# Opening stage of a cross-attention kernel anew: image tokens' keys and values row by row of the weights, in nine accumulators

**Trace summary.** How to read it: one execution, slowest core, us unless ns; L and a number is a source line. 1 busy time by engine, 2 the same in 40 slices (tenths; PEclk the granted TensorE clock), 3 DMA queues, 4 the chain that set the end, 5 groups by cost and what they waited for, 6 DMA issues and landing times.

```text
span 2082.7 us, 51860 instructions
## 1 busy us (share of the span) xinstructions
PE 2040.6 (98%) x16888; PEld 1899.3 (91%) x16888; DVE 1182.9 (57%) x2624; ACT 1233.0 (59%) x4079; POOL 694.4 (33%) x1462
## 2 busy tenths in 40 slices
PE   6899999999999999999999999999999999999999
PEld 6799999989999989999989999989999999899999
DVE  7655655555665555565556665556555556633333
ACT  6366666666666666666666666666666666511110
POOL 4333333333333333333333333333333333323332
PEclk9999999999999999999999999999999999999999
DMA  8577777767777767777767777777777777666665
GB/s 272 121 117 123 123 123 120 120 115 122 123 123 122 120 115 120 123 123 120 119 101 115 113 118 120 120 120 120 120 119 120 120 119 134 174 218 222 220 223 192
DMA packets 165224, 284.75 MB, mean 137 GB/s; under 512 B 13984, under 2 KB 117792, under 8 KB 160704
## 3 DMA queue, kind: packets, MB, share of 16 engines
q1 hardware_dynamic: 164928, 281.21, 70.2%
HBM read 112.72 MB, written 42.60 MB: 75 GB/s over the span
## 4 chain that ended last, share of the span: by engine, by line
PE 92%; DVE 3%; issue 1%; DMA 1%; ACT 1%; SPq 0%; POOL 0%; DVEq 0%; ACTq 0%; POOLq 0%
PE acc L879 69%; PE pv L944 7%; PE scores L975 7%; PE scoresT L990 7%; PE scoresT L960 2%; DVE wk_lo L724 1%; ACT scores L634 1%; DMA x_in<-in_x_dram 1%; DVE neg_max L797 1%; DVE wv_lo L724 0%; DMA stacked<-qk 0%; DMA spare<-in_L_xattn_w_k_ip_dram 0%; DVE wq_lo L724 0%; POOL x_in L555 0%; DVE mask L710 0%
## 5 line engine op out<-in xcount | busy, mean ns | idle before, releaser
L634 ACT ACTIVATE scores<-scores,neg_max 128x248 f32<-128x248 f32 x1280 | 562.2, 439 | 338.8 <-DVE neg_max L797 338.1
L677 ACT ACTIVATE probsT<-scoresT 128x1024 f32<-128x1024 f32 x320 | 331.1, 1035 | 193.8 <-PE scoresT L990 193.6
L530 POOL TENSOR_TENSOR shift<-neg_max,logs 128x8 f32<-128x8 f32 x320 | 64.5, 202 | 1116.1 <-ACT logs L647 1005.6
L879 PE MATMUL acc<-cT_hi,wk_hi 128*128 128x248 f32 (+1 forms) x1320 | 373.4, 283 | 16.1 <-DVE wk_lo L724 14.3
L797 DVE TENSOR_REDUCE neg_max<-scores 128x4 f32<-128x992 f32 x320 | 377.4, 1179 | 0.0
L879 PE MATMUL acc<-cT_hi,wk_lo 128*128 128x248 f32 (+2 forms) x1344 | 374.8, 279 | 0.0
L879 PE MATMUL acc<-cT_lo,wk_hi 128*128 128x248 f32 (+1 forms) x1320 | 367.5, 278 | 0.0
L879 PE MATMUL acc<-wv_hi,cT_hi 128*128 128x320 f32 x1056 | 334.8, 317 | 2.1 <-DVE v L744 1.9
L879 PE MATMUL acc<-wv_hi,cT_lo 128*128 128x320 f32 x1056 | 326.9, 310 | 0.0
L879 PE MATMUL acc<-wv_lo,cT_hi 128*128 128x320 f32 x1056 | 326.9, 310 | 0.0
L879 PEld LDWEIGHTS acc<-cT_hi,wk_hi 128*128 128x128 f32 x1320 | 251.3, 190 | 31.2 <-issue 25.4
(11 more groups left out here) (77 smaller groups left out, 4105.1 us busy)
## 6 DMA issues: line engine op xcount, KB each, us to landing
stacked<-qk SPq DMA_DIRECT2D x480, 256.0 KB, 6.3
ctx_in<-in_ctx_cols_dram SPq DMA_DIRECT2D x32, 1024.0 KB, 6.0
x_in<-in_x_cols_dram SPq DMA_DIRECT2D x32, 640.0 KB, 8.6
attn_dram<-attnT SPq DMA_DIRECT2D x160, 128.0 KB, 4.3
late<-attn_dram SPq DMA_DIRECT2D x30, 640.0 KB, 7.2
late<-in_x_dram SPq DMA_DIRECT2D x30, 640.0 KB, 5.1
out_dram<-x_in SPq DMA_DIRECT2D x16, 640.0 KB, 6.2
out_dram<-ctx_in SPq DMA_DIRECT2D x15, 640.0 KB, 6.0
```

Source lines behind the costliest of these rows:

```text
L530: nc.gpsimd.tensor_tensor(shift[:, r, :, :], neg_max[:, r, :, :], logs[:, r, :, :], ALU.subtract).then_inc(shift_step, 1)
L634: ins = nc.scalar.activation(scores[:, h, 0:TEXT], scores[:, h, 0:TEXT], ACT.Exp, bias=neg_max[:, r, 0, h:h + 1], accum_out=sums[:, r, 0, ...
L677: nc.scalar.activation(probsT[:, t, :, :], scoresT[:, :, :], ACT.Exp).then_inc(probsT_done, 1)
L879: mm = nc.tensor.matmul(to, stationary(s_part, n), moving(m_part, n), start=(n == 0 and s_part == 0 and m_part == 0), stop=(n == blocks - ...
```

**Old kernel.**

| what | before |
|---|---|
| median of 3 runs | 2082.6 us (2081.3 to 2082.76) |
| profiled execution, its time | 2084.51 us |
| its span | 2082.7 us |
| PE busy | 2040.6 us (98%) |
| PEld / DVE / ACT / POOL busy | 91% / 57% / 59% / 33% |
| first matmul starts | 12.71 us |
| first scores start | 80.17 us |

**Reference program.**

```python
q = _split_heads(hidden_states @ w_q, HEADS)
k = _split_heads(text @ w_k, HEADS)
v = _split_heads(text @ w_v, HEADS)
out_text = _merge_heads(_sdpa(q, k, v))
mask_ip = _ip_mask(bbox, B, S, hidden_states.dtype)
k_ip = _split_heads(ip_h @ w_k_ip, HEADS)
v_ip = _split_heads(ip_h @ w_v_ip, HEADS)
out_ip = _merge_heads(_sdpa(q, k_ip, v_ip, mask=mask_ip))
out = (out_text + IP_SCALE * out_ip) @ w_out + b_out + residual
```

**Patch.** The host permutes the columns of w_q, w_k and w_k_ip, so that all rows are split as they lie. The context of the image tokens comes in four parts between the first weight rows. Keys, then values, of the image tokens are computed row by row of the weights: each row is multiplied into all five key items (then all four value items), whose sums stand in nine PSUM places, among them banks that the scores use later. The rows of w_k and w_v follow as soon as the row that they replace is used. ScalarE and VectorE, no longer GpSimd, split the first sample's x and context; GpSimd splits two rows of w_v. ScalarE evicts the image values. The masks, the key rows' copies and the loads for the second sample move into the first sample's steps. Three staging places move to `probsT`, so that the first place of `stacked` is free during the loads.

```diff
     SPLITS = [[], [], [], [("x", 0)], [("x", 1)], [("x", 2)], [("c", 0)], [("c", 1)], [("c", 2)], [("c", 3)]]
     SETUP = [("k_ip", c) for c in range(CHUNKS)] + [("v", n) for n in range(2 * QB)]
-    SETUP_HI = sum(item[0] != "v" for item in SETUP)
-    KEYS_IP = SETUP.index(("v", 0))
+    SETUP_HI = CHUNKS
     RING = 3
-    assert len(SETUP) % RING == 0
     ROWS_K_IP, ROWS_V_IP, ROWS_Q = CB, 2 * CB, 2 * CB + DB
     ROWS_K, ROWS_V = ROWS_Q + CB, ROWS_Q + 2 * CB
-
-    SETUP_WORK = []
-    for item, rows in ((0, 8), (1, 11), (2, 14), (3, 17), (4, 20)):
-        SETUP_WORK += [("r", r) for r in range(sum(kind == "r" for kind, _ in SETUP_WORK), rows)] + [("i", item)]
-    SETUP_WORK += [("r", 20), ("r", 21), ("r", 22), ("r", 23), ("i", 5)]
-    SETUP_WORK += [("r", 24), ("r", 25), ("r", 26), ("r", 27), ("i", 6), ("r", 28), ("i", 7), ("i", 8)]
-    assert (CB, DB) == (8, 5)
+    ROWS_POOL = (ROWS_K + 1, ROWS_K + 4)
+    ROWS_DVE = ROWS_V - len(ROWS_POOL)
+
+
+    def rows(at, end):
+        return [("r", n) for n in range(at, end)]
+
+    SETUP_WORK = [step for n in range(len(C_PARTS)) for step in [("p", n)] + rows(2 * n, 2 * n + 2)]
+    SETUP_WORK += rows(ROWS_K_IP, ROWS_V_IP + 2) + [("i", n) for n in range(CHUNKS)] + rows(ROWS_V_IP + 2, ROWS_Q)
+    SETUP_WORK += [("x", n) for n in range(len(X_PARTS))] + [("c", n) for n in range(len(C_PARTS))]
+    SETUP_WORK += rows(ROWS_Q, ROWS_K) + [("i", CHUNKS + n) for n in range(2 * QB)] + rows(ROWS_K, ROWS_V)
+    assert (CB, DB, len(C_PARTS)) == (8, 5, 4)
     def item_number(b, item):
         return len(SETUP) + ITEMS * b + ORDER.index(item)
+
+    def freed(b, item):
+
+        return CHUNKS + ITEMS * b + ORDER.index(item) + 1
     def bank(turn, item):
         return (ITEMS * turn + ORDER.index(item)) % RING
...
@@ -220,7 +227,9 @@
         SPARE = STACKS * HC * 2 * S
         with nc.sbuf_tensor("spare", [P, SPARE], F32) as spare:
-            STAGES = SPARE // D
+            STACK = SPARE // STACKS
+            STACK_ROWS = (SPARE - STACK) // D
...
@@ -278,6 +287,8 @@
         scoresT = psum("scoresT", [P, HC, S])
         pv = psum("pv", [P, 512])
         shiftsT = scoresT[0:DH, 0, :]
+        ip_acc = [pv, acc[:, 0, :], acc[:, 1, :], acc[:, 2, :], scores[:, 0, :]] + [
+            t.rearrange("p h k -> p (h k)") for t in (scores[:, 2:4, :], scoresT[:, 0:2, :], scoresT[:, 2:4, :])] + [pv]
...
@@ -295,23 +306,20 @@
         def stage(n):
-            whole = spare[:, (n % STAGES) * D:(n % STAGES + 1) * D]
-            return by_head(whole, False) if n < ROWS_K_IP or ROWS_V_IP <= n < ROWS_K else whole
+            room, at = (spare, STACK + n % STAGES * D) if n % STAGES < STACK_ROWS else (
+                probsT.rearrange("p t h q -> p (t h q)"), (n % STAGES - STACK_ROWS) * D)
+            return room[:, at:at + D]
         def split_row(n, part):
             _, hi, lo, r = W_ROWS[n]
-            whole = (hi, lo)[part][:, r, :]
-            return by_head(whole, True) if n < ROWS_K_IP or ROWS_V_IP <= n < ROWS_K else whole
-
-        def by_head(row, permuted):
-            if permuted:
-                return row.rearrange("p (c d h) -> p c h d", h=HC, d=DH)
...
@@ -353,21 +361,16 @@
         with nc.Block() as block:
             @block.sync
             def _(sp):
-                sp.dma_start(ctx_in[:, 0, :, :], ip_cols).then_inc(ctx_loaded, 16)
-                sp.dma_start(ident_sb[:, :], ident).then_inc(const_in, 16)
-                sp.dma_start(grid_sb[:, :, :], grid).then_inc(const_in, 16)
-                sp.dma_start(box[:, :, :, :].rearrange("p b m k -> p (b m k)"), boxes.rearrange(
-                    "b m k -> (b m k)").unsqueeze(0).to_broadcast([P, B * BOXES * 4])).then_inc(box_in, 16)
                 for n, (w, _, _, r) in enumerate(W_ROWS):
+                    if n < CB and n % 2 == 0:
+                        sp.dma_start(ctx_in[:, 0, n:n + 2, :], ip_cols[:, n:n + 2, :]).then_inc(ip_in[n // 2], 16)
                     if n >= STAGES:
                         sp.wait_ge(w_split, n - STAGES + 1)
-                    sp.dma_start(spare[:, (n % STAGES) * D:(n % STAGES + 1) * D], w[r * P:(r + 1) * P, :]) \
-                        .then_inc(stage_in[n % STAGES], 16)
-                    if n == ROWS_V_IP - 1:
+                    sp.dma_start(stage(n), w[r * P:(r + 1) * P, :]).then_inc(stage_in[n % STAGES], 16)
+                    if n == ROWS_Q - 1:
                         sp.dma_start(x_in[:, 0, :, :], x_cols[0]).then_inc(x_loaded, 16)
                         sp.dma_start(ctx_in[:, 1, :, :], ctx_cols[0]).then_inc(ctx_loaded, 16)
-                sp.dma_start(probsT[ROWS:P, 0, :, :], key_rows).then_inc(key_rows_loaded, 16)
-                sp.wait_ge(acc_free, len(SETUP))
+                sp.wait_ge(ip_out, 2 * QB)
                 sp.dma_start(in_blocks(v_ip_dram), v[:, :, :]).then_inc(v_ip_saved, 16)
                 sp.wait_ge(v_ip_saved, 16)
                 sp.dma_start(v[TAIL:P, 1, :], v_ip_dram[0:IP, :]).then_inc(v_ip_loaded, 16)
@@ -379,7 +382,11 @@
                             cb, _, c = got
                             sp.wait_ge(pv_out, chunk_number(cb, c) + 1)
                             sp.dma_start(attn_dram[cb, :, c, :], attnT[:, c % 2, :]).then_inc(attn_saved[c % 2], 16)
-                        if s == 0 and cur and not last(b):
+                        if first(b) and s == 2:
+                            sp.wait_ge(w_split, ROWS_DVE)
+                            sp.wait_ge(w_split_late, len(ROWS_POOL))
+                            sp.dma_start(probsT[ROWS:P, 0, :, :], key_rows).then_inc(key_rows_loaded, 16)
+                        if s == (2 if first(b) else 0) and cur and not last(b):
                             sp.wait_ge(acc_full, item_number(b, ORDER[0]))
                             sp.dma_start(ctx_in[:, turn % 2, :, :], ctx_cols[b + 1]).then_inc(ctx_loaded, 16)
...
@@ -492,23 +499,11 @@
                     nc.gpsimd.tensor_tensor(rest, raw, leading.bitcast(F32), ALU.subtract).then_inc(c_lo_done, 1)
                 nc.gpsimd.memset(shifts[:, :, :].bitcast(F32), 0.0).then_inc(shifts_cleared, 1)
-                pool.wait_ge(c_lo_done, len(C_PARTS))
-                pool.wait_ge(x_loaded, 16)
-                pool.wait_ge(ctx_loaded, 32)
-                for n in range(len(X_PARTS)):
-                    split_x(0, 0, n)
-                for n in range(len(C_PARTS)):
-                    split_ctx(0, 1, n)
-                pool.wait_ge(c_lo_done, 2 * len(C_PARTS))
-                pool.wait_ge(key_rows_loaded, 16)
-                pool.wait_ge(w_split, len(W_ROWS))
+                for n in ROWS_POOL:
+                    pool.wait_ge(w_hi, n + 1)
+                    nc.gpsimd.tensor_tensor(split_row(n, 1), stage(n), split_row(n, 0).bitcast(F32), ALU.subtract) \
+                        .then_inc(w_split_late, 1)
                 pool.wait_ge(shifts_cleared, 1)
-                for slot in range(STACKS):
-                    if slot:
-                        pool.wait_ge(key_rows_in, slot)
-                    nc.gpsimd.tensor_copy(stacked[ROWS:P, slot, :, 1, :], probsT[ROWS:P, 0, :, :]) \
-                        .then_inc(key_rows_in, 1)
-                pool.wait_ge(key_rows_in, STACKS)
                 def period(b, turn, prev, cur):
...
@@ -578,30 +571,49 @@
                 nc.scalar.add_instruction(mybir.InstLoadActFuncSet(
                     name=nc.get_next_instruction_name(), act_func_set_id=EXP_AND_LN, engine=mybir.EngineType.Activation))
+                act.dma_start(ident_sb[:, :], ident).then_inc(const_in, 16)
+                act.dma_start(grid_sb[:, :, :], grid).then_inc(const_in, 16)
+                act.dma_start(box[:, :, :, :].rearrange("p b m k -> p (b m k)"), boxes.rearrange(
+                    "b m k -> (b m k)").unsqueeze(0).to_broadcast([P, B * BOXES * 4])).then_inc(box_in, 16)
+
                 def row_hi(n):
-                    if n == ROWS_Q:
-                        act.wait_ge(acc_full, KEYS_IP)
-                    if n == ROWS_K:
-                        act.wait_ge(acc_full, len(SETUP))
+                    if n in (ROWS_Q + CB - 1, ROWS_K + CB - 1):
+                        act.wait_ge(acc_full, CHUNKS if n < ROWS_K else len(SETUP))
+                    elif n >= ROWS_Q:
+                        act.wait_ge(ip_rows, n - ROWS_Q + 1 if n < ROWS_K else CB - 1 + n - ROWS_K + 1)
                     act.wait_ge(stage_in[n % STAGES], 16 * (n // STAGES + 1))
                     nc.scalar.activation(split_row(n, 0), stage(n), ACT.Copy).then_inc(w_hi, 1)
-                def ip_leading():
-
-                    act.wait_ge(ctx_loaded, 16)
-                    for at, end in C_PARTS:
-                        nc.scalar.activation(cT_hi[:, 0, at:end, :], ctx_in[:, 0, at:end, :], ACT.Copy) \
+                def leading(kind, n):
+
+                    at, end = X_PARTS[n] if kind == "x" else C_PARTS[n]
+                    if kind == "x":
+                        act.wait_ge(x_loaded, 16)
```

(178 more changed lines are left out.)

**Effect.** New time over old: 0.9934, so faster.

The kernel after takes 2069.28 us (median of 5 runs, 2066.82 to 2073.1), the kernel before 2082.76 us in the same comparison (2081.3 to 2086.67): a ratio of 0.9934, with a 95% interval of 0.9917 to 0.9952. It is faster by 13.5 us; 22 us were forecast, and the time lies 1.3 us above the range.

A forecast was written before the change was run, and what follows sets the result against it. The prediction took VectorE's row splits to bound the old opening and the loads the new one: first scores near 58 instead of 80 us, so 2082.6 - 22 = 2060.6; it predicted 2060.5 us, between 2053 and 2068.

The forecast's parts named there:

- What bound the opening: Opening, 44 to 60 us: VectorE busy 15.82 of 16 us, held by row splits, 1.9 us permuted against 0.75 plain.
- When the first scores come: End of the opening: loads bind, last row near 46 us, then splitting, evicting, 7.64 us transfer; scores near 58, not 80.17.
- not 343: Opening's loads: about 14.9 MB at up to 343 GB/s, as between 26 and 35 us, after a slower first 12 us.
- not at 6: Start of the opening: TensorE begins once the first parts and row are split, estimated at 6 us instead of 12.71.
- the gain is 80 - 58 = 22 us, all on the path: Whole kernel: first scores at 58 instead of 80 us shorten the time by all 22 us, 2082.6 to 2060.6.
- The rival that was named: First steps: masks, key-row copies and second sample's loads hold up chunks, steady rhythm no earlier, 2087 us; chance of slower 0.02.

**Why the prediction was right about the opening and wrong about the time.**

The main cause of the measured outcome is that the opening, not the loop, changed its length, and that the loop then gave a third of it back: the second sample starts its softmax shifts 22.45 us sooner (115.06 against 137.51 us), and the jumps back to the loop's head cost 20.0 us in place of 13.1, so that 15.6 us are left in the traces and 13.5 us in the medians. The loss is due to one instruction of SyncE more ahead of the loop: with that instruction alone taken out again the new kernel took 2060.66 us, 24 us less than the kernel before, and with one idle wait alone put into the old kernel that one went from 2084.66 to 2094.05 us. By these medians the instruction costs 8.6 us in the new kernel and 9.4 in the old.

- **What bound the opening: right.** The prediction named VectorE, held by permuted rows and by GpSimd's splits beside it. In the old kernel plain rows alone brought the second sample 9.5 us forward; masks moved into the first steps, and the first sample's splits moved from GpSimd to ScalarE and VectorE, brought it 7.2 more. A split of 128 x 640 took 1.9 us permuted and beside GpSimd, 1.25 us permuted and alone (the first eight rows of the old kernel, 10.01 us), 1.4 us plain and beside it, 0.76 us plain and alone. The section "Who interferes with whom" of the Trainium skill's page "SBUF — State Buffer" says that VectorE instructions with two inputs in SBUF contend with GpSimd instructions that read it, since the second input comes through a read interface that both share. The traces agree in direction, with 1.4 against 0.76 us.
- **When the first scores come: right, in part by luck.** 58 us were estimated from the loads (14.9 MB, the last row landing near 46 us), the last splits and the transfer of queries and keys; they came at 56.9 us. The transfers reached 398 GB/s between 26 and 35 us, not 343, but fell to 316 behind that, and the last row, issued at 39.1 us, landed about 45 us: the errors nearly cancelled. The first matmul started at 7.39 us and not at 6.
- **The step that failed: "the gain is 80 - 58 = 22 us, all on the path".** It took for granted that what is won ahead of the loop arrives at the end whole, since a sample's work in the loop is unchanged. A sample does take 53.43 us in both kernels. But once in six samples the engines jump back, SyncE then stops once more a fixed number of instructions into its stream, and one instruction more ahead of the loop put this stop in front of the next sample's context load in place of behind it. The loads then start together and late; after the first jump the last piece of the transfer of queries and keys (`stacked`) behind them took 11.28 us, against at most 8.9 before, and TensorE waited for such transfers, 6.0 us over the loop, where it had not waited at all. The sum lacked this term: 6.9 us in the traces. Its size is rough: in kernels without this stop in front of the context load the jumps cost 11.4 to 15.7 us, with it 20.0 and 23.3, one trace each.
- **The rival that was named did not come.** It was that the masks, key rows and second sample's loads, now inside the first steps, hold up the chunks there. They do lengthen single steps: the second chunk's transfer of queries and keys takes 12.59 us behind these loads, and TensorE is busy for only 7.39 us between 60 and 70 us. Yet the second sample still stands 22.45 us sooner, only 0.8 us less than the first scores (23.3).

That the order by rows in nine accumulators is what the change is about does not make it the largest part: without it, but with plain rows, later masks and no GpSimd splits, the kernel took 2067.10 us, as little as the whole change with the stop in its bad place. What that kernel leaves out (the order by rows and its accumulators, the parted context load with the earlier first matmul, 7.39 against 11.97 us, and some smaller moves) is worth 5.8 us at the second sample; which part of it counts was not tried.

**What to carry to other kernels.**

When work ahead of a loop changes, compare the period of the loop at its jumps back, not only inside: one instruction that comes once per unit of work, followed through the timeline of both kernels, shows where a gain is given back. If the engine that issues the loads jumps back, its stop behind the jump should not stand in front of the load that the next step waits for longest; a few waits that hold at once, put ahead of the loop, move it (eight instructions more took the new kernel from 2069.28 to 2061.74 us, one more made the old one slower). And a change of several parts deserves its cheapest part tried alone: the host's permutation alone was 9.5 of 22.45 us.

**What the runs showed of the hardware.**

The stop of SyncE after the jump back belongs to a place in its stream of instructions. Counted in the traces, it falls ahead of the ninth instruction behind the branch in the kernel before and ahead of the eighth in the kernel after, at all four jumps of each; the loop has 271 instructions in both, and one more stands ahead of it in the kernel after. Taken out, or put into the kernel before, that instruction moved the stop by one transfer (behind or ahead of the context load), and eight more took it out of this group of transfers: medians of 2060.66, 2069.28 and 2061.74 us for the new kernel with one less, as it is, and with eight more.

In the loop's first pass, which no jump precedes, a shorter stop shows at the same place. SyncE's issues there, before:

```profile
117.64 0.37 SPq L384 DMA_DIRECT2D ctx_in<-in_ctx_cols_dram  x1
118.60 0.35 SPq L385 DMA_DIRECT2D x_in<-in_x_cols_dram  x1
```

and after:

```profile
94.55 0.37 SPq L384 DMA_DIRECT2D attn_dram<-attnT  x1
95.60 0.37 SPq L391 DMA_DIRECT2D ctx_in<-in_ctx_cols_dram  x1
```

The gap with the stop in it is 0.59 us before (behind the context load) and 0.68 us after (ahead of it); after the first jump the same gaps are 1.09 and 1.65 us.

That SyncE waits for code there is inferred from the fixed place; no trace shows it directly. The section "Instruction fetch mechanics" of the Trainium skill's page "Runtime: NRT & Kernel Launch" says that engines fetch code ahead in blocks and that a taken branch breaks this. The traces agree in that the stop keeps its place in the stream and is longer behind a jump back. By the medians, the place of this stop was worth 8.6 us of 2069 in the new kernel, for a single instruction, and 9.4 us in the old one.
